# Rotation and squares of q and k read the two PSUM banks crosswise while an attention layer fills

**Profiler page.** One profiled execution on the slowest core, in us unless ns is written; L12 is line 12 of the kernel. 1 busy time (PEld: TensorE's weight loads), 2 busy tenths in 40 slices (PEclk: granted clock), 3 DMA queues, 4 the chain that ended last, 5 costly groups with the idle time before them and its releaser, 6 DMA issues. The chain is left out here.

```text
span 1196.1 us, 23538 instructions
## 1 busy us (share of the span) xinstructions
PE 1106.0 (92%) x8062; PEld 622.9 (52%) x8062; DVE 955.0 (80%) x982; ACT 895.8 (75%) x2232; POOL 897.4 (75%) x760
## 2 busy tenths in 40 slices
PE   8899999999999897899999997897899999997995
PEld 4454554545454443566666665332466666665442
DVE  3899999999999994988888883345888888885355
ACT  3989898898989852788888887422688988888443
POOL 1799999999999974998898884002998988885601
PEclk9999999999999998999999999998999999999998
DMA  4631412213132202201110000000111100100002
GB/s 103 228 125 46 132 63 88 103 47 124 45 123 71 80 1 41 65 22 28 25 26 22 20 21 10 10 0 2 28 29 25 27 18 24 26 21 10 1 1 70
DMA packets 41727, 58.31 MB, mean 49 GB/s; under 512 B 7386, under 2 KB 28612, under 8 KB 41668
## 3 DMA queue, kind: packets, MB, share of 16 engines
q1 hardware_dynamic: 39588, 57.21, 16.1%
q10 hardware_dynamic: 2080, 0.35, 0.2%
HBM read 40.51 MB, written 2.36 MB: 36 GB/s over the span
## 5 line engine op out<-in xcount | busy, mean ns | idle before, releaser
L1323 DVE TENSOR_TENSOR_SCAN hb<-dA,pB 128x1024 f32<-128x1024 f32 x128 | 290.7, 2283 | 12.7 <-PE pB L566 7.5
L1669 POOL TENSOR_TENSOR hb<-hb,csb 128x1024 f32<-128x1024 f32 x104 | 244.2, 2361 | 15.1 <-DVE hb L1323 15.0
L585 PE MATMUL pY<-hb,ident 128*128 128x512 f32 x464 | 221.5, 596 | 4.2 <-POOL hb L1667 4.0
L1702 POOL TENSOR_TENSOR qk<-t 128x1024 f32<-128x1024 f32 x64 | 151.2, 2363 | 98.6 <-DVE t L1441 98.6
L1191 ACT ACTIVATE P<-P,less 128x128 f32<-128x128 f32 x512 | 198.1, 392 | 1.4 <-DVE less L1462 1.4
L990 ACT ACTIVATE dA<-delta,nA 128x510 f32<-128x510 f32 x256 | 164.4, 709 | 23.0 <-DVE hb L1323 20.7
L1730 POOL TENSOR_TENSOR P<-P,rs 128x1024 f32<-128x1024 f32 x64 | 121.4, 1897 | 55.5 <-DVE rs L1477 55.5
L713 PE MATMUL pA<-wqkv,hT 128*128 128x512 f32 x256 | 127.0, 620 | 22.2 <-ACT qk_sq L1164 16.9
L585 PEld LDWEIGHTS pY<-hb,ident 128*128 128x128 f32 x464 | 84.4, 191 | 82.7 <-issue 69.6
L1725 POOL TENSOR_TENSOR qk<-qk,rn 128x1024 f32<-128x1024 f32 x64 | 122.8, 1918 | 5.0
L1314 DVE TENSOR_TENSOR pB<-du,pB 128x1024 f32<-128x1024 f32 x80 | 96.9, 1212 | 5.0 <-PE pB L569 4.8
(11 more groups left out here) (185 smaller groups left out, 2495.9 us busy)
## 6 DMA issues: line engine op xcount, KB each, us to landing
csb<-c_rows SPq DMA_DIRECT2D x64, 512.0 KB, 3.8
Vm<-V SPq DMA_DIRECT2D x64, 128.0 KB, 2.4
hT<-xT SPq DMA_DIRECT2D x64, 64.0 KB, 1.8
x0T<-xT SPq DMA_DIRECT2D x2, 1024.0 KB, 11.5
out<-rows SPq DMA_DIRECT2D x8, 256.0 KB, 3.6
xin<-in_L_attn_x SPq DMA_DIRECT2D x7, 256.0 KB, 4.4
wqkv<-in_L_ffn_wqkv SPq DMA_DIRECT2D x2, 768.0 KB
w1f<-in_L_ffn_w SPq DMA_DIRECT2D x2, 341.0 KB
```

What stands on the lines that cost most here:

```text
L585: mm = nc.tensor.matmul(pY[:, q // NG, :], ident[:], hb[HB[q]][:, k, :], start=False, stop=(q % NG == NG - 1 and k == states - 1), skip_gr ...
L1323: nc.vector.tensor_tensor_scan(hb[HB[q]][:].rearrange("p k t -> p (k t)"), dA[q % NDA][:].rearrange("p k s t -> p (k s t)"), pB[:, q % 2]. ...
L1669: nc.gpsimd.tensor_tensor(state[:], state[:], csb[:, q % NG], ALU.mult).then_inc(hc_done, 1)
L1702: nc.gpsimd.tensor_tensor(qk[j][:], t1[j % 2][:], t2[j % 2][:], ALU.add).then_inc(A["qk_rotated"], 1)
```

**Timings so far.**

- median of 3 runs: 1192.95 us (1192.32 to 1195.86)
- profiled execution: 1197.92 us, span 1196.1 us
- TensorE matmul busy: 1106.0 us (92%)
- VectorE busy: 955.0 us (80%)
- ScalarE busy: 895.8 us (75%)
- GpSimd busy: 897.4 us (75%)
- granted TensorE clock, mean: 0.983 of full speed

**Task.**

```python
def _layer(x, wqkv, qs, ksc, wo, lg, lb, w1, b1, w2, b2):
    h = shift_token(x)
    qkv = h @ wqkv                          # 128 -> 3 * 512, 8 heads of 64
    q, k, v = jnp.split(qkv, 3, axis=-1)
    q, k, v = (to_heads(q), to_heads(k), to_heads(v))
    q = l2norm(q) * qs
    k = l2norm(k) * ksc
    q, k = rotary_xpos(q, k)                # x * cos * scale + rotate_half(x) * sin * scale
    o = local_attention(q, k, v)            # windows of 64, this one and the one before
    ...
```

**Modification.** For tiles 1 to 4 of layer 0 and 0 to 4 of layer 1, VectorE rotates q's bank first and then k's, in six instructions of half the size in place of three; ScalarE squares k's bank first and then q's, in two activations in place of one. VectorE's k turn waits for ScalarE's square of k (`fill_k_squared`), and ScalarE's q turn waits for VectorE's rotation of q (`fill_q_rotated`). TensorE waits for both engines' last turns before it writes pA again. All other tiles go as before.

```diff
+        fill_q_rotated = sem("fill_q_rotated")
+        fill_k_squared = sem("fill_k_squared")
...
+        FILL = 5
+
+        def filling(l, t):
+            return not below(t, 1 - l) and below(t, FILL)
...
                     if not below(t, 1):
                         pe.wait_ge(A["squared"], A0["squared"] + t)
+                    if filling(l, t - 1):
+                        pe.wait_ge(A["rotation_parts"], A0["rotation_parts"] + t)
...
                 def square(t):
+                    if filling(l, t):
+                        fills = l * FILL + t
+                        act.wait_ge(A["qk_made"], A0["qk_made"] + t + 1)
+                        if t > 0:
+                            act.wait_ge(A["squares_summed"], A0["squares_summed"] + t)
+                        nc.scalar.activation(qk_sq[:, 1, :], pA[:, 1, :], ACT.Square).then_inc(fill_k_squared, 1)
+                        act.wait_ge(fill_q_rotated, fills)
+                        nc.scalar.activation(qk_sq[:, 0, :], pA[:, 0, :], ACT.Square).then_inc(A["squared"], 1)
+                        return
                     act.wait_ge(A["rotation_parts"], A0["rotation_parts"] + t + 1)
...
                     v4 = lambda x: x[:].rearrange("p c (h d) -> p c h d", d=HD)
+                    if filling(l, t):
+                        fills = l * FILL + t
+                        for c in range(2):
+                            if c == 1:
+                                dve.wait_ge(fill_k_squared, fills)
+                            nc.vector.tensor_tensor(v4(t1[j % 2])[:, c], v4(pA)[:, c], f["tc"][:, pos, c].unsqueeze(1).to_broadcast([128, HEADS, HD]),
+                                                    ALU.mult)
+                            for r in range(2):
+                                o, n_ = 32 * r, 32 - 32 * r
+                                mm = nc.vector.tensor_tensor(v4(t2[j % 2])[:, c, :, o:o + 32], v4(pA)[:, c, :, n_:n_ + 32],
+                                                             f["ts"][:, pos, c, o:o + 32].unsqueeze(1).to_broadcast([128, HEADS, 32]), ALU.mult)
+                            mm.then_inc(A["rotation_parts"] if c else fill_q_rotated, 1)
+                        return
```

**Estimate beforehand.** GpSimd was taken to set the pace, with a loop of 8.2 us a tile in the fills. Layer 0's 5.8 us and layer 1's 5.6 us sum to 11.4: 1192.95 + 11.4 = 1204.3 us, range 1200.5 to 1208.0.

**Outcome.** Run time went up by 1.1%.

The changed kernel took 1206.33 us (median of 4 runs, 1204.24 to 1210.96) against 1192.63 us of the kernel before beside it. The ratio is 1.0109, with a 95% interval of 1.008 to 1.0139: slower by 13.0 us (9.5 to 16.6). The profiled execution has a span of 1209.2 us against 1196.1, with a mean granted clock of 0.979 against 0.983.

The account below looks back on a forecast made before the run.

Parts of the forecast that it names:

- a chain that begins with the rotation of the tile before: In the fills, VectorE's k turn waits for k's square, behind length factors awaiting GpSimd's bounds: 8.2 us a tile.
- The first normalisation of P in layer 0: GpSimd's normalise in layer 0 was to start near 495.6 us instead of 489.83, after tile 4's rotation and VectorE's reciprocal.
- Layer 0's fill: Filling of the first attention layer, tiles 1 to 4: normalise 5.8 us late.
- layer 1's: Fill of layer 1, with the same loop: 5.6 us late, expected from its waits.
- the tile more ahead of the loop: Layer 1 has one tile more ahead of the loop, which saves about 0.8 us.
- The terms of the loop: Per fill tile: 4.60 us to bounds, 1.24 to logarithm, activations 0.4, half square 0.6, half rotation 1.3, hand-offs 0.1.
- The half square: ScalarE's square of one bank in the fill, added in series to the loop: 0.6 us, estimated from the whole one.
- the half rotation: VectorE's rotation of one bank in the fill, added in series to the loop: 1.3 us, estimated from the whole one.
- GpSimd runs without idle time after the fill: Once a layer has filled, GpSimd takes 7.63 us a tile without idle time, so a late first normalisation delays the rest.
- The small cost of short instructions: Smaller risk in VectorE's fill rotations: six short instructions in place of three; no size given.
- the way to the other side: Factors always ready before VectorE needs k: nine tiles each give back some 0.9 us, about 1185 us; faster 0.05.

**Why the prediction was right.**

**The cause: k's rotation was put behind a chain that begins with the rotation of the tile before.** The changed kernel is 13.0 us slower (9.5 to 16.6) because in the fills of the two attention layers each tile had to wait for this chain through three engines: 11.28 us of the 13.1 us between the two profiled executions lie there. The prediction said that VectorE's k turn waits for ScalarE's square of k, that ScalarE issues this square behind the length factors of the tile before, and that those hang on GpSimd's bounds, which stand behind the rotated addition of that same tile. The trace of the changed kernel shows exactly that: VectorE idle 3.42 us for the square, ScalarE idle 6.54 us for the bounds, and GpSimd's rotated additions 8.27 us apart where 8.2 was forecast. When ScalarE issued the squares ahead of the factors, with all else of the change kept, the additions of layer 0 came 5.76 us apart and the kernel took 1194.55 us against 1194.14 of the kernel before. When, in the kernel before, VectorE's sine products were made to wait for the factors of the tile before, with nothing else of the change, they came 7.72 us apart, the two fills were 8.95 us longer, and the kernel took 1207.38 us. That this time is no less than that of the changed kernel (1206.33) is in part due to something outside the fills that the trace does not fully account for.

The Trainium skill (PSUM — Partial Sum Buffer, Engine vs sequencer instructions) calls the queues of ScalarE, VectorE and GpSimd "strict FIFO". The trace agrees: from 472.78 to 476.55 us, 3.8 us, ScalarE stood idle with k ready in PSUM, because the logarithm stood first.

**The delays.** The first normalisation of P in layer 0 was forecast at 495.6 us and started at 495.64. Layer 0's fill was to lose 5.8 us and lost 5.93; layer 1's was to lose 5.6 and lost 5.35. The sum of the two, 11.4 us, came out as 11.28 us in the trace. That the start agrees to 0.04 us is partly luck: the layer began 0.12 us sooner, and its fill lost 0.13 us more than forecast. In layer 1 two errors met: the tile more ahead of the loop was to save 0.8 us and saved 1.17, so the rest lost 6.52 us where 6.4 were implied. The terms of the loop held because each was read from a duration of the kernel before: 4.60 us from the rotated addition to the bounds was 4.59, and 1.24 to the logarithm was 1.23. The half square was sized at 0.6 and took 0.58; the half rotation was sized at 1.3 and took about 1.35 (0.61 between the first two instructions and 0.74 for the two sine products).

**Nothing of it was caught up, but not for the reason given.** The prediction said that GpSimd runs without idle time after the fill, at 7.63 us a tile, so that the delay reaches the end of the layer. This was read from the first two normalisations alone, and as a statement on the layer it is wrong: between the fill and the end of layer 0 GpSimd waited 27.1 us for VectorE's reciprocal in the kernel before and 26.8 us in the changed one. The first of these waits, before and after:

```profile
529.04 1.90 POOL L1730 TENSOR_TENSOR P<-P,rs 128x1024 f32<-128x1024 f32 x1 [1.03 <-DVE rs L1477]
```

```profile
534.85 1.90 POOL L1761 TENSOR_TENSOR P<-P,rs 128x1024 f32<-128x1024 f32 x1 [1.03 <-DVE rs L1508]
```

The wait is 1.03 us in both, and the normalisation is still 5.81 us late, so VectorE was late by the same amount and the wait was no slack. The stretch from the first normalisation to the last update of x of feed-forward layer 0 was 331.98 us against 331.85. The forecast that the delay is handed on came true; which chain of engines hands it on was not tested.

**What missed.** The time was forecast at 1204.3 us and measured at 1206.33, inside the range of 1200.5 to 1208.0. The excess of the profiled execution over the two fills is mostly one stretch near the end of layer 1, 1.74 us longer at a granted clock of 0.72 and 0.85 in place of 1.00. The sum had no term for it, and nothing ties it to the change: the same stretch was 268.48 to 269.93 us in all four other kernels that were profiled, two of which could not be told in time from the kernel before. Only the profiled execution of the kernel before, with 266.89 us, had no dip there. There is one such execution of each kernel, so why the clock dips, and whether this also makes up the excess of the medians, stays open. The small cost of short instructions was named as a risk outside the sum: in a kernel with the short instructions alone the two fills were 1.43 us longer and the kernel 3.5 us slower (1.4 to 5.6), of which the trace shows only the smaller part at the change. In the changed kernel the six instructions of tile 1 made its rotated addition 0.19 us later, ahead of the loop, and k's three are the half rotation in the loop.

**The gain that was meant.** The prediction gave the way to the other side as 0.9 us for each of nine tiles, 1185 us, if the square were never held up. The 0.9 us itself was there: in the changed kernel TensorE began the next projection 0.98 us sooner. With the hold-up taken away, by squares ahead of the length factors, the kernel was still level with the one before (ratio 1.0012, 0.9998 to 1.0027), and its fills were 0.87 us shorter in layer 0 and 0.38 us longer in layer 1, there at a lower granted clock. Once pA was free sooner, GpSimd was the limit at 5.76 us a tile, no less than what it had already needed in part of the old fill; for the last tile of layer 0 the square then stood behind the exponentials of another tile, and VectorE's reciprocal behind that. So even without the loop most of the 0.9 us a tile had no place to go, which the estimate of 1185 us had left out.

**What to carry to other kernels.**

When an engine's instruction is made to wait for another engine, look at what stands ahead of it in that other engine's order, and follow those instructions back: if the chain arrives at the waiting instruction's own output for the tile before, its length becomes the period of the loop as soon as it is longer than what set the pace until then. A hand-off between two engines in both directions makes each inherit the other's queue; put the short square ahead of the work that waits for a third engine, or leave the engines one behind the other. And where a third engine sets the pace, freeing a buffer 0.9 us sooner is worth only as much as that engine's idle time.

**What the runs showed of the hardware.**

Two engines reading different banks of PSUM at once did not slow each other by more than 0.02 us. In the kernel with the squares first, ScalarE's square of k and VectorE's cosine product of q began at the same moment and took 0.60 and 0.69 us. In the changed kernel, where in tile 2 each of them ran while the other engine left pA alone, they took 0.58 and 0.69:

```profile
472.80 0.60 ACT L1175 ACTIVATE qk_sq<-pA 128x512 f32<-128x512 f32 x1 [2.39 <-PE pA L722]
```

```profile
472.80 0.69 DVE L1464 TENSOR_TENSOR t<-pA,tc 128x512 f32<-128x512 f32 x1 [0.42 <-PE pA L722]
```

The Trainium skill (PSUM — Partial Sum Buffer, Specifications (TRN2)) says that ScalarE and VectorE can access PSUM in parallel at full bandwidth while they do not meet in a bank; these two rows agree.

The time went with TensorE's granted clock, by more than the smaller effects here. Over the 25 runs of the unchanged kernel on one chip the mean clock was 0.978 to 0.988 and the time 1198.6 to 1189.1 us, the slowest at the lowest clock and the fastest at the highest.
